# A mixture-of-experts stage that is entered in two column chunks, with its last norm and its router placed among the first experts

## The chip, the cores and the metric

The kernel runs on the 8 cores of one Trainium2 chip, one program for all of them. Each core takes half of one of four sequences with the 384 positions in front of it (1024 columns, of which 640 are kept through the later layers), so no core waits for another. The metric is the device time in microseconds (us) of the slowest core. Engines are named as in the profile: PE is TensorE (PEld its weight loads), ACT is ScalarE, DVE is VectorE, POOL is GpSimd, SP issues the DMAs.

## The reference

The input x has shape 4 x 1024 x 128. Four blocks follow each other, each of the form `x = x + layernorm(block(layernorm(x)))`:

```python
x = x + _layernorm(_L0_attn_ref(_layernorm(x), ...))   # selective state-space scan, 16 states
x = x + _layernorm(_L0_ffn_ref(_layernorm(x), ...))    # 8 experts, top 2 of them per token
x = x + _layernorm(_L1_attn_ref(_layernorm(x), ...))   # dynamic convolution, 31 taps, 16 heads
x = x + _layernorm(_L1_ffn_ref(_layernorm(x), ...))    # 6 layers of windowed attention and gated FFN
...
def _L0_ffn_ref(x, w_router, w_up, b_up, w_down, b_down):
    logits = jnp.einsum('bsd,ed->bse', x, w_router)
    top_logits, idx = jax.lax.top_k(logits, K)
    router_weights = jax.nn.softmax(top_logits, axis=-1)
    h = jnp.einsum('eud,bsd->bseu', w_up, x) + b_up[None, None]
    h = jax.nn.gelu(h, approximate=False)
    y = jnp.einsum('edu,bseu->bsed', w_down, h) + b_down[None, None]
    y_k = jnp.take_along_axis(y, idx[..., None], axis=2)
    out = jnp.einsum('bskd,bsk->bsd', y_k, router_weights)
    return out
```

Between the scan and the experts stand two norms: that of the scan's output, with x added to it, and that of the sum, which is what router and experts read.

## The kernel before

Activations lie with the 128 features on the partitions and the positions along the columns. The instructions of each engine are written out by hand in the order in which they run. Engines wait for each other by semaphores; nothing is reordered. The stages that the change touches are these.

**The scan** (`ssm_stage`) runs over 16 states. For each one DVE scans `h` over 640 columns (L383) and multiplies it by C into `hc` (L390), and PE adds `hc` into banks 6 and 7 by a product with the identity (`y_mm`, L271, 512 and 128 columns). After the last one DVE forms `x_b` in one operation on 640 columns (L399).

**The entry**: two calls of `norm_pass` on the three chunks of `WINDOW` (256, 256 and 128 columns). The first makes `x_in` (the norm of `x_b`, plus the input) and the second makes `x_a` (the norm of `x_in`). In a pass each chunk goes through PE (`centre`, L136), ACT (Square, L153), PE (`mean`, L141), ACT (Ln L158, Exp L160) and DVE (L170, or L174 and L175). All three chunks of the first pass come before the second pass on each engine.

**Weights for the layers**: `layer_vo` (16 products of 64 rows, L1467) multiplies Wv by Wo for half a layer at a time, `layer_vo_keep` (ACT, two copies of 128x512, L1482) keeps the result as `w_vo`. These parts n = 0 to 3 are spread over the end of the scan and the entry. SP loads the operands of part n + 2 when part n is done.

**The experts** (`mix_stage`): 24 steps i, 8 experts on each of three chunks of 256, 256 and 128 columns. `up(i, h)` for h = 0, 1 (L523) makes two of the four hidden tiles of 128 units in bank h, ACT takes the Gelu of each (`gelu(i, h)`, two instructions, L574), `down(i)` (L545) multiplies back. `up(i, h)` waits until `gelu(i - 1, h)` has emptied its bank. The router is `route` (PE, L506, five products of 8 columns behind four products on the mask that only keep PE busy, L107), `route_keep` (ACT, L552), `route_top` (DVE, 12 small operations, each waiting for the one before, L585 to L597), `route_exp` (ACT, L557, behind the ninth of them), `route_gates` and `gate_rest` (DVE), `gate_part` (ACT) and `gate_turn` (PE, L513). Gelu and Exp are in different function tables of ACT, so a table is loaded at each change (`gelu_set`, L911, and `exp_set`, L914).

Of the kernel before, what the change touches and what calls it, by code (L numbers as in the profile page):

```python
# [118 lines left out]
def norm_pass(nc, k, chunks, src, dst, res=None, ready=None, vo=None):  # L119
# [12 lines left out]
    def tensor(pe):  # L132
# [10 lines left out]
        if vo:  # L143
            pe.wait_ge(k.L["vo_kept"], vo)
            layer_vo(nc, k, pe, vo, 6)

    def scalar(act):
        if ready and ready(0) == k.stage_done:

            act.preload_act_table_set("natural_log_exp_and_others")  # L150
# [10 lines left out]
        if vo:  # L161
            layer_vo_keep(nc, k, act, vo, 6)
# [13 lines left out]

    return {"tensor": tensor, "scalar": scalar, "vector": vector}
# [21 lines left out]
def ssm_stage(nc, k, dram, normed):  # L199
# [22 lines left out]
    most, few = BANK, MAIN - BANK  # L222
# [10 lines left out]
    def tensor(pe):  # L233
# [54 lines left out]
        for n in range(N_ST):  # L288
# [14 lines left out]
            if n == N_ST - 2:  # L303
                layer_vo(nc, k, pe, 0, 4)
        y_mm(N_ST - 1)
        pe.wait_ge(k.L["vo_kept"], 1)
        layer_vo(nc, k, pe, 1, 4)

    def scalar(act):
# [19 lines left out]

        act.wait_ge(S["a_gap"], 2)  # L330
# [11 lines left out]
        layer_vo_keep(nc, k, act, 0, 4)  # L342
        layer_vo_keep(nc, k, act, 1, 4)

    def vector(dve):
# [52 lines left out]
        dve.wait_ge(S["a_y_mm"], N_ST)  # L398
        nc.vector.scalar_tensor_tensor(out=x_b[:, PAD:PAD + MAIN], in0=u_all[:, PRE:SLEN],  # L399
                                       scalar=avec[:, N_ST + 1:N_ST + 2], in1=k.banks[:, 6 * BANK:6 * BANK + MAIN], op0=ALU.mult,  # L400
                                       op1=ALU.add).then_inc(S["a_out"], 1)
# [17 lines left out]
    k.stage_done = (S["a_out"], 1)  # L419
# [34 lines left out]
def mix_stage(nc, k, dram, normed):  # L454
# [452 lines left out]
    def vo_keep(act, n):  # L907
        layer_vo_keep(nc, k, act, n, 2)
# [564 lines left out]
def layer_vo_keep(nc, k, act, n, first):  # L1473

    layer, part = divmod(n, 2)
    act.wait_ge(k.L["vo_done"], n + 1)
    if n >= SPILLED + 2:
        act.wait_ge(k.L["vo_stored%d" % part], 16 * (layer - SPILLED // 2))
    for half in range(2):
        head = HP * half + 4 * part  # L1480
        to = k.vo_out[:, part, half, :, :] if n >= SPILLED else k.w_vo[:, layer, head:head + 4, :]
        ins = nc.scalar.activation(to, k.bank[first + half][:, :].rearrange("p (h d) -> p h d", h=4), ACT.Copy)  # L1482
# [69 lines left out]
def layers_stage(nc, k, dram):  # L1552
# [927 lines left out]
```

## Time and profile before

| | us |
|---|---|
| median of 3 runs | 760.93 (760.22 to 760.97) |
| the profiled execution, its own time | 761.11 |
| its longest span, core 7 (first to last instruction) | 759.3 |
| its shortest span, core 6 | 756.6 |
| PE busy, core 7 | 722.4 (95% of the span) |
| cores with a stretch at half the PE clock between 77 and 82 us | 0, 2 and 7 |
| ACT, DVE, POOL busy, core 7 | 615.9, 585.6, 442.8 |

The profiled execution's time is 1.8 us more than its longest span; this rest lies before the first and after the last instruction. The time is that of the slowest core, so a stretch must be read on more than one core.

### The profile page before, as it was taken

What the parts mean: (1) busy time and instruction counts of PE and PEld (TensorE: products, weight loads), DVE (VectorE), ACT (ScalarE), POOL (GpSimd) and SP (SyncE); (2) the same over time, 40 slices, a digit from 0 to 9 for tenths busy, and PEclk for the clock granted to TensorE, in tenths of its full rate; (3) what the DMA queues carried; (4) which work ended last, traced back from release to release, by engine and by line L of the source; (5) the groups of instructions that cost most, each with busy time, mean ns of one, the idle gap of its engine ahead of it and who ended that gap; (6) DMA issues with size and microseconds to landing.
All of it is one profiled execution on the core that took longest, in us unless ns stands there. A gap on an engine that the chain in (4) does not pass through costs nothing.

```text
span 759.3 us, 16628 instructions; the slowest of 8 cores (756.6 to 759.3 us)
## 1 busy us (share of the span) xinstructions
PE 722.4 (95%) x5919; PEld 529.5 (70%) x5919; DVE 585.6 (77%) x1048; ACT 615.9 (81%) x1186; POOL 442.8 (58%) x275
## 2 busy tenths in 40 slices
PE   8778999997987999999999999999999999999997
PEld 2335777885744677777777777777777777777875
DVE  4995323588888888888888888888888888888653
ACT  5886647786466789999898998999988899989975
POOL 3882021378788776557656676657566676666320
PEclk9999999999999999999999999999999999999999
DMA  6923000003620100012000210013000200000000
GB/s 182 315 79 87 25 0 2 1 1 112 198 80 9 46 12 2 2 57 92 2 2 19 77 57 1 2 57 93 1 1 2 86 2 1 2 1 2 1 3 18
DMA packets 13766, 32.85 MB, mean 43 GB/s; under 512 B 3068, under 2 KB 5724, under 8 KB 12148
## 3 DMA queue, kind: packets, MB, share of 16 engines
q1 hardware_dynamic: 13684, 31.79, 13.0%
q8 instruction: 48, 0.79, 0.4%
q14 instruction: 34, 0.28, 0.1%
HBM read 27.26 MB, written 4.52 MB: 42 GB/s over the span
## 4 chain that ended last, share of the span: by engine, by line
PE 79%; POOL 5%; DVE 3%; issue 2%; ACT 2%; POOLq 0%; DVEq 0%; ACTq 0%
PE banks L1920 15%; PE banks L1655 13%; PE banks L1807 8%; PE banks L1898 8%; PE banks L1750 7%; PE banks L1989 6%; PE banks L523 4%; PE banks L545 4%; POOL tap_acc L868 4%; PE banks L1883 3%; PE banks L2020 3%; PE banks L1950 1%; PE banks L1731 1%; PE banks L1958 1%; DVE conv_prod L833 1%
## 5 line engine op out<-in xcount | busy, mean ns | idle before, releaser
L1708 POOL TENSOR_TENSOR qk_rot<-qk_rot,rot_b 128x1024 f32<-128x1024 f32 x60 | 142.1, 2369 | 0.1
L1863 POOL TENSOR_TENSOR prob<-prob,row_inv 128x1024 f32<-128x1024 f32 x29 | 55.2, 1903 | 148.3 <-DVE row_inv L1858 148.3
L1715 POOL TENSOR_TENSOR qk_rot<-qk_rot,rnorm 128x1024 f32<-128x1024 f32 x60 | 114.3, 1905 | 27.7 <-ACT rnorm L1679 27.7
L1920 PEld LDWEIGHTS banks<-y_t,w_vo 128*128 128x128 f32 x960 | 117.9, 191 | 15.8 <-issue 13.4
L1920 PE MATMUL banks<-y_t,w_vo 128*128 128x128 f32 x960 | 127.6, 277 | 0.4 <-DVE y_t L1626 0.3
L1655 PE MATMUL banks<-w_qk,x_a 128*128 128x512 f32 x240 | 121.5, 607 | 2.4 <-DVE rot_b L1702 2.4
L1701 DVE TENSOR_TENSOR qk_rot<-banks,rot 128x512 f32<-128x512 f32 x120 | 82.9, 691 | 22.6 <-ACT qk_sq L1661 22.2
L1661 ACT ACTIVATE qk_sq<-banks 128x512 f32<-128x512 f32 x120 | 71.7, 597 | 22.7 <-PE banks L1655 18.6
L1702 DVE TENSOR_TENSOR rot_b<-banks,rot 128x512 f32<-128x512 f32 x120 | 81.6, 680 | 0.0
L1994 ACT ACT_TABLE_LOAD x60 | 77.0, 1283 | 1.0
L1750 PE MATMUL banks<-ident,qk_rot 128*128 128x128 f32 x480 | 73.9, 278 | 3.5 <-issue 2.1
L1750 PEld LDWEIGHTS banks<-ident,qk_rot 128*128 128x128 f32 x480 | 54.8, 141 | 27.3 <-issue 25.8
L1668 DVE TENSOR_REDUCE norm_sq<-qk_sq 128x16 f32<-128x1024 f32 x60 | 72.8, 1213 | 0.8
L1623 ACT ACTIVATE q_z<-banks 64x512 f32<-64x512 f32 x120 | 70.6, 589 | 2.9 <-PE banks L1750 1.1
L1807 PE MATMUL banks<-k_t,q_z 128*64 128x64 f32 x1920 | 69.1, 225 | 2.9 <-ACT banks L1795 2.9
L1807 PEld LDWEIGHTS banks<-k_t,q_z 128*64 128x64 f32 x1920 | 60.8, 138 | 12.6 <-ACT banks L1795 8.3
L1898 PE MATMUL banks<-prob_t,x_keys 64*128 64x512 f32 x240 | 67.7, 641 | 0.1
L1989 PEld LDWEIGHTS banks<-xn,w 128*128 128x128 f32 x360 | 42.4, 179 | 23.7 <-issue 23.7
L574 ACT ACTIVATE moe_hid<-banks,evec 128x256 f32<-128x256 f32 (+1 forms) x96 | 35.8, 438 | 24.2 <-PE banks L523 23.0
L1655 PEld LDWEIGHTS banks<-w_qk,x_a 128*128 128x128 f32 x240 | 38.7, 191 | 21.8 <-issue 14.7
L1989 PE MATMUL banks<-xn,w 128*128 128x128 f32 x360 | 52.6, 283 | 0.5 <-DVE xn L1975 0.5
L1623 ACT ACTIVATE y_t<-banks 128x512 f32<-128x512 f32 x89 | 50.0, 596 | 3.3 <-PE banks L1898 2.3
(211 smaller groups left out, 1424.2 us busy)
## 6 DMA issues: line engine op xcount, KB each, us to landing
w_qk<-in_w_qk SPq DMA_DIRECT2D x6, 1024.0 KB, 5.0
vo_mem<-vo_out SPq DMA_DIRECT2D x8, 512.0 KB, 4.2
w_vo<-vo_mem SPq DMA_DIRECT2D x4, 1024.0 KB, 4.9
wv_t<-in_wv_t SPq DMA_DIRECT2D x12, 256.0 KB, 3.0
w_o<-in_w_o SPq DMA_DIRECT2D x12, 256.0 KB, 3.4
w_up<-in_w_up SPq DMA_DIRECT2D x1, 2048.0 KB
w_dn<-in_w_dn SPq DMA_DIRECT2D x1, 2048.0 KB
w<-in_w SPq DMA_DIRECT2D x6, 341.0 KB, 3.3
```

The source lines that it names most:

```text
L1623: return nc.scalar.activation(out, src, ACT.Copy)
L1655: nc.tensor.matmul(bank[j % 2][:, :], x_a[:, blk(n)], w_qk[:, layer % 2, j * BANK:(j + 1) * BANK], start=True, stop=True).then_inc(S["proj ...
L1701: nc.vector.tensor_tensor(by_half(qk_rot[:, u, part]), raw, table(0), ALU.mult)
L1702: nc.vector.tensor_tensor(by_half(rot_b[:, part]), raw[:, :, ::-1, :], table(2 * DH), ALU.mult).then_inc(S["crossed%d" % j], 1)
L1708: nc.gpsimd.tensor_tensor(both, both, rot_b[:, side * INNER:(side + 1) * INNER], ALU.add).then_inc(S["rope%d" % side], 1)
L1715: nc.gpsimd.tensor_tensor(heads, heads, rnorm[:, u, side * HEADS:(side + 1) * HEADS].unsqueeze(2).broadcast_to([P, HEADS, DH]), ALU.mult). ...
L1750: ins = nc.tensor.transpose(turn_bank(u, 1 + j)[:, m * P:(m + 1) * P], qk_rot[:, u, (4 * j + m) * P:(4 * j + m + 1) * P], ident[:, :])
L1807: ins = nc.tensor.matmul(scores[64 * hpl:64 * hpl + 64, (2 * hpp + w2) * 2 * WIN:(2 * hpp + w2 + 1) * 2 * WIN], q_z[:, u, hp, w, :, :].rea ...
L1898: ins = nc.tensor.matmul(out_bank(u, w2)[:, :], x_keys[64 * w2:64 * w2 + 64, g % 3, wb, :], prob_t[64 * w2:64 * w2 + 64, wb, :, :].rearran ...
L1920: ins = nc.tensor.matmul(out_bank(u, 6)[:, 0:BLK], w_vo[:, layer % 2, HP * r + hp, :], y_t[:, i, :], start=(i == 0), stop=(i == HEADS - 1))
L1989: ins = nc.tensor.matmul(to[0:m, j * BLK:(j + 1) * BLK], w1[:, s, col + r:col + r + m], xn[:, :], start=True, stop=True)
L1994: act.preload_act_table_set(name)
```

## The change

The entry is made in two chunks of 256 and 384 columns (`ENTRY`) in place of three, and the engines alternate between the two norms of the two chunks. It begins before the scan is over: the last `hc`, the last `y_mm` and `x_b` are cut into the same two chunks. `layer_vo` 1 is cut in halves that stand on both sides of the last `y_mm`, and DVE in place of ACT keeps parts 1, 2 and 3. The last norm of the second chunk leaves the entry: its `centre` stands behind `up(0, 0)`, its square behind `gelu(0, 0)`, its `mean` behind `up(0, 1)` and its Ln and Exp behind `gelu(0, 1)`, with a table load on each side. The router's products stand behind `up(1, 1)` and `route_keep` behind `gelu(1, 1)`; the four products on the mask are gone.

```diff
+ENTRY = [(0, 2 * P), (2 * P, MAIN - 2 * P)]
...
+    def tensor(pe):
+        pe.wait_ge(k.L["vo_kept"], 1)
+        centre(pe, 0, 0)
+        layer_vo(nc, k, pe, 1, 0, range(2, 4))
+        variance(pe, 0, 0)
+        centre(pe, 0, 1)
+        pe.wait_ge(scanned[0], 2)
+        layer_vo(nc, k, pe, 2, 6)
+        centre(pe, 1, 0)
+        variance(pe, 0, 1)
+        variance(pe, 1, 0)
+        pe.wait_ge(k.L["vo_kept"], 3)
+        layer_vo(nc, k, pe, 3, 6)
+
+    def scalar(act):
+        square(act, 0, 0)
+        log(act, 0, 0)
+        root(act, 0, 0)
+        square(act, 0, 1)
+        square(act, 1, 0)
+        log(act, 0, 1)
+        root(act, 0, 1)
+        log(act, 1, 0)
+        root(act, 1, 0)
+
+    def vector(dve):
+        layer_vo_keep(nc, k, dve, nc.vector.tensor_copy, 1, 0)
+        added(dve, 0)
+        layer_vo_keep(nc, k, dve, nc.vector.tensor_copy, 2, 6)
+        scaled(dve, 0)
+        added(dve, 1)
+        layer_vo_keep(nc, k, dve, nc.vector.tensor_copy, 3, 6)
+        scaled(dve, 1)
...
+        pe.wait_ge(S["a_scan"], N_ST)
+        layer_vo(nc, k, pe, 1, 0, range(2))
         y_mm(N_ST - 1)
-        pe.wait_ge(k.L["vo_kept"], 1)
-        layer_vo(nc, k, pe, 1, 4)
...
     def route(pe):
         pe.wait_ge(k.G["moe_loaded"], 96)
-        pe.wait_ge(k.L["const_loaded"], 32)
-        pe.wait_ge(k.N["n_rstd"], normed + len(WINDOW))
-        keep_busy(nc, pe, k.mask[:, 0, :], bank[3], 4)
-        pe.wait_ge(k.N["n_out"], normed + len(WINDOW))
-        pe.wait_ge(k.L["vo_kept"], 4)
+        pe.wait_ge(k.N["n_out"], normed + len(ENTRY))
...
+        if i == 0:
+            pe.wait_ge(k.G["moe_loaded"], 96)
+            pe.wait_ge(k.L["vo_kept"], 2)
+            pe.wait_ge(k.N["n_out"], normed + 1)
...
     def tensor(pe):
-        route(pe)
         up(pe, 0, 0)
+        k.last_centre(pe)
         up(pe, 0, 1)
+        k.last_variance(pe)
         up(pe, 1, 0)
         up(pe, 1, 1)
+        route(pe)
         down(pe, 0)
...
     def scalar(act):
         gelu_set(act)
         gelu(act, 0, 0)
+        k.last_square(act)
         gelu(act, 0, 1)
-        route_keep(act)
+        exp_set(act)
+        k.last_log(act)
+        k.last_root(act)
+        gelu_set(act)
         gelu(act, 1, 0)
         gelu(act, 1, 1)
+        route_keep(act)
         exp_set(act)
         route_exp(act)
         gelu_set(act)
...
-            normed = k.norm_outs
-            parts.append(norm_pass(nc, k, WINDOW, window(k.x_in), window(k.x_a), vo=3))
+            normed = k.norm_outs + 2
+            parts.append(entry_norms(nc, k, done))
```

In `entry_norms` the first argument behind the engine is the norm (0 makes `x_in`, 1 makes `x_a`) and the next is the chunk. `n_out` counts DVE's results in the order of `vector`: `added(0)`, `scaled(0)`, `added(1)`, `scaled(1)`. The first `up` waits for the third of them (`normed + 1`, where `normed` is the count at the entry plus 2), the router for the fourth.

On ACT, from the end of the entry to the first Gelu behind the router; `moe_hid` is the Gelus' result, `nsq` and `nrstd` are the norms'. Before:

```order
L160 ACTIVATE nrstd<-nrstd 128x128
L1482 ACTIVATE w_vo<-banks 128x512 x2
L911 ACT_TABLE_LOAD
L574 ACTIVATE moe_hid<-banks,evec 128x256 x4
L552 ACTIVATE logits<-banks 128x40
L574 ACTIVATE moe_hid<-banks,evec 128x256 x4
L914 ACT_TABLE_LOAD
L557 ACTIVATE top<-top 128x5
L911 ACT_TABLE_LOAD
```

Now:

```order
L1002 ACT_TABLE_LOAD
L665 ACTIVATE moe_hid<-banks,evec 128x256 x2
L196 ACTIVATE nsq<-banks 128x384
L665 ACTIVATE moe_hid<-banks,evec 128x256 x2
L1005 ACT_TABLE_LOAD
L204 ACTIVATE nrstd<-banks,eps 128x384
L208 ACTIVATE nrstd<-nrstd 128x384
L1002 ACT_TABLE_LOAD
L665 ACTIVATE moe_hid<-banks,evec 128x256 x4
L643 ACTIVATE logits<-banks 128x40
L1005 ACT_TABLE_LOAD
L648 ACTIVATE top<-top 128x5
```

Three norm instructions and two table loads moved in between the Gelus of the first expert and those of the second, and the logits moved behind these.

On PE at the same place; `w_up` is the experts' first product, `w_dn` their second. Before:

```order
L1467 MATMUL banks<-w_o,wv_t 128x128 x8
L107 MATMUL banks<-mask 128x512 x4
L506 MATMUL banks<-w_router,x_a 128x8 x5
L523 MATMUL banks<-x_a,w_up 128x256 x8
L545 MATMUL banks<-moe_hid,w_dn 128x256 x4
```

Now:

```order
L1565 MATMUL banks<-w_o,wv_t 128x128 x8
L612 MATMUL banks<-x_a,w_up 128x256 x2
L192 MATMUL banks<-x_in,centre 128x384
L612 MATMUL banks<-x_a,w_up 128x256 x2
L200 MATMUL banks<-nsq,mean 128x384
L612 MATMUL banks<-x_a,w_up 128x256 x4
L591 MATMUL banks<-w_router,x_a 128x8 x5
L636 MATMUL banks<-moe_hid,w_dn 128x256 x4
```

The first `up` stands right behind the last part of the layers' weights, and the router's products between `up(1, 1)` and `down(0)`.

On DVE, from the last `hc` to the router. Now (before there stand one `hc`, one `x_b`, the pairs of L174 and L175 for three chunks and three of L170):

```order
L478 TENSOR_TENSOR hc<-h,banks 128x256
L478 TENSOR_TENSOR hc<-h,banks 128x384
L488 SCALAR_TENSOR_TENSOR x_b<-u_norm,avec,banks 128x256
L488 SCALAR_TENSOR_TENSOR x_b<-u_norm,avec,banks 128x384
L1580 COPY w_vo<-banks 128x512 x2
L213 TENSOR_TENSOR nout<-banks,nrstd 128x256
L214 TENSOR_TENSOR x_in<-nout,u_full 128x256
L1580 COPY w_vo<-banks 128x512 x2
L219 TENSOR_TENSOR x_a<-banks,nrstd 128x256
L213 TENSOR_TENSOR nout<-banks,nrstd 128x384
L214 TENSOR_TENSOR x_in<-nout,u_full 128x384
L1580 COPY w_vo<-banks 128x512 x2
```

The copies of `w_vo` came to DVE, and `x_in` of the second chunk stands behind `x_a` of the first.

## Rows read from the trace of the kernel before

**Rows 1.** Span and mean granted PE clock of two of the cores

```profile
core 3: 757.4 us, clock 0.996
...
core 7: 759.3 us, clock 0.992
```

**Rows 2.** Timeline of PE, core 7: start, duration, instructions, idle before

```profile
63.79 1.35 PE L271 MATMUL banks<-hc,ident 128*128 128x512 f32 x4 [0.79 <-DVE hc L390]
65.06 1.16 PE L1467 MATMUL banks<-w_o,wv_t 64*128 64x128 f32 x16
...
75.39 1.02 PE L107 MATMUL banks<-mask 128*128 128x512 bf16 x4 [0.77 <-ACT nrstd L160]
76.37 1.25 PE L506 MATMUL banks<-w_router,x_a 128*128 128x8 f32 x10
77.48 5.41 PE L523 MATMUL banks<-x_a,w_up 128*128 128x256 f32 x16
82.72 1.89 PE L545 MATMUL banks<-moe_hid,w_dn 128*128 128x256 f32 x8
84.44 1.89 PE L523 MATMUL banks<-x_a,w_up 128*128 128x256 f32 x8
...
89.72 0.45 PE L513 MATMUL banks<-ident_bf,gate 128*24 128x128 bf16 x5
```

**Rows 3.** Timeline of PE, core 3, and its last `down` of the stage

```profile
77.48 4.03 PE L523 MATMUL banks<-x_a,w_up 128*128 128x256 f32 x16
81.35 1.89 PE L545 MATMUL banks<-moe_hid,w_dn 128*128 128x256 f32 x8
...
88.35 0.45 PE L513 MATMUL banks<-ident_bf,gate 128*24 128x128 bf16 x5
...
168.34 1.16 PE L545 MATMUL banks<-moe_hid,w_dn 128*128 128x128 f32 x8
```

**Rows 4.** One stretch of core 7: busy by engine, then granted clock, DMA share, GB/s

```profile
77.90:81.30 3.40, 3.40 (x10) 2.69 (x9) 0.00 (x0) 1.28 (x4) 0.00 (x0) 0.50 0.00 0
```

**Rows 5.** Timeline of PE, core 7, the last `down` of the stage

```profile
169.70 1.16 PE L545 MATMUL banks<-moe_hid,w_dn 128*128 128x128 f32 x8
```

**Rows 6.** Timeline of DVE, core 7

```profile
61.33 1.55 DVE L383 TENSOR_TENSOR_SCAN h<-banks,h_pre,dbu 128x640 f32<-128x640 f32 x1
62.91 0.82 DVE L390 TENSOR_TENSOR hc<-h,banks 128x640 f32<-128x640 f32 x1
65.17 0.88 DVE L399 SCALAR_TENSOR_TENSOR x_b<-u_norm,avec,banks 128x640 f32<-128x640 f32 x1 [1.44 <-PE banks L271]
69.44 0.42 DVE L174 TENSOR_TENSOR nout<-banks,nrstd 128x256 f32<-128x256 f32 x1 [3.39 <-ACT nrstd L160]
```

**Rows 7.** Timeline of ACT, core 7

```profile
60.20 0.80 ACT L341 ACTIVATE banks<-decay,a_neg 128x640 f32<-128x640 f32 x1 [0.53 <-DVE h L383]
...
68.49 0.47 ACT L158 ACTIVATE nrstd<-banks,eps 128x256 f32<-128x256 f32 x1 [0.41 <-PE banks L141]
68.99 0.42 ACT L160 ACTIVATE nrstd<-nrstd 128x256 f32<-128x256 f32 x1
...
76.24 1.28 ACT L911 ACT_TABLE_LOAD   x1
```

**Rows 8.** Timeline of ACT, core 3

```profile
80.22 0.20 ACT L552 ACTIVATE logits<-banks 128x40 f32<-128x40 f32 x1
80.69 1.70 ACT L574 ACTIVATE moe_hid<-banks,evec 128x256 f32<-128x256 f32 x4 [0.26 <-PE banks L523]
...
85.23 0.84 ACT L574 ACTIVATE moe_hid<-banks,evec 128x256 f32<-128x256 f32 x2
```

**Rows 9.** Timeline of DVE, core 3: the router's first and ninth operation

```profile
80.52 0.20 DVE L585 TENSOR_REDUCE top<-logits 128x5 f32<-128x40 f32 x1 [4.93 <-ACT logits L552]
...
82.37 0.16 DVE L594 TENSOR_TENSOR top<-top 128x5 f32<-128x5 f32 x1
```

**Rows 10.** The page's DMA issues: median us to landing at the end

```profile
w_o<-in_w_o SPq DMA_DIRECT2D x12, 256.0 KB, 3.4
```

More of the change, by code:

```diff
@@ L175, in vector, with entry_norms, centre, square @@
                 nc.vector.tensor_tensor(dst(at, n), k.nout[:, at:at + n], res(at, n), ALU.add).then_inc(N["n_out"], 1)
+    return {"tensor": tensor, "scalar": scalar, "vector": vector}
+ENTRY = [(0, 2 * P), (2 * P, MAIN - 2 * P)]
+def entry_norms(nc, k, scanned):
+    N, bank, x_a, x_b, x_in = k.N, k.bank, k.x_a, k.x_b, k.x_in
+    base, links = k.norm_outs, k.norm_links
+    k.norm_outs, k.norm_links = base + 4, links + 2
+    turn = lambda kind, c: base + 2 * kind + c
+    bare = lambda c: slice(ENTRY[c][0], sum(ENTRY[c]))
+    cols = lambda c: slice(PAD + ENTRY[c][0], PAD + sum(ENTRY[c]))
+    centred = lambda c: bank[4 + c][:, 0:ENTRY[c][1]]
+    spread = lambda c: bank[2][:, 0:ENTRY[c][1]] if c else bank[4][:, 2 * P:2 * P + ENTRY[c][1]]
+    def centre(pe, kind, c):
+        pe.wait_ge(*((N["n_out"], turn(0, c) + 1) if kind else (scanned[0], c + 1)))
+        src = x_in if kind else x_b
+        nc.tensor.matmul(centred(c), k.centre[:, :], src[:, cols(c)], start=True, stop=True).then_inc(N["n_cen"], 1)
+    def square(act, kind, c):
+        act.wait_ge(N["n_cen"], turn(kind, c) + 1)
+        nc.scalar.activation(k.nsq[:, bare(c)], centred(c), ACT.Square).then_inc(N["n_sq"], 1)
+    def variance(pe, kind, c):
+        pe.wait_ge(N["n_sq"], turn(kind, c) + 1)
+        nc.tensor.matmul(spread(c), k.mean[:, :], k.nsq[:, bare(c)], start=True, stop=True).then_inc(N["n_var"], 1)
+    def log(act, kind, c):
+        act.wait_ge(N["n_var"], turn(kind, c) + 1)
+        nc.scalar.activation(k.nrstd[:, bare(c)], spread(c), ACT.Ln, bias=k.eps[:, 0:1]).then_inc(N["n_log"], 1)
+    def root(act, kind, c):
+        act.wait_ge(N["n_log"], turn(kind, c) + 1)
+        nc.scalar.activation(k.nrstd[:, bare(c)], k.nrstd[:, bare(c)], ACT.Exp, scale=-0.5).then_inc(N["n_rstd"], 1)
+    def added(dve, c):
+        dve.wait_ge(N["n_rstd"], turn(0, c) + 1)
+        ch = Chain(dve, N["n_link"], links + c)
+        ch.link(nc.vector.tensor_tensor(k.nout[:, bare(c)], centred(c), k.nrstd[:, bare(c)], ALU.mult))
+        nc.vector.tensor_tensor(x_in[:, cols(c)], k.nout[:, bare(c)], k.u_full[:, PRE + ENTRY[c][0]:PRE + sum(ENTRY[c])],
+                                ALU.add).then_inc(N["n_out"], 1)
+    def scaled(dve, c):
+        dve.wait_ge(N["n_rstd"], turn(1, c) + 1)
+        nc.vector.tensor_tensor(x_a[:, cols(c)], centred(c), k.nrstd[:, bare(c)], ALU.mult).then_inc(N["n_out"], 1)
+    def tensor(pe):
[29 more added lines that the diff above has]
+        scaled(dve, 1)
+    k.last_centre, k.last_square = lambda pe: centre(pe, 1, 1), lambda act: square(act, 1, 1)
+    k.last_variance, k.last_log, k.last_root = lambda pe: variance(pe, 1, 1), lambda act: log(act, 1, 1), lambda act: root(act, 1, 1)
@@ L328, in b_keep, with act_copy @@
             nc.scalar.activation(b_rep[:, n % 2, :], k.banks[:, b_bank(n) * BANK:(b_bank(n) + 2) * BANK], ACT.Copy).then_inc(S["a_b"], 1)
+        def act_copy(out, src):
+            return nc.scalar.activation(out, src, ACT.Copy)
         act.wait_ge(S["a_gap"], 2)
@@ L397, in vector @@
         by_c(N_ST - 1)
[L398 to L401, printed above, removed]
+        for c, (at, n) in enumerate(ENTRY):
+            dve.wait_ge(S["a_y_mm"], N_ST + c)
+            nc.vector.scalar_tensor_tensor(out=x_b[:, PAD + at:PAD + at + n], in0=u_all[:, PRE + at:PRE + at + n],
+                                           scalar=avec[:, N_ST + 1:N_ST + 2], in1=bank[6 + c][:, 0:n], op0=ALU.mult,
+                                           op1=ALU.add).then_inc(S["a_out"], 1)
     def gpsimd(pool):
@@ L1470, in layer_vo, with layer_vo_keep @@
         ins.then_inc(k.L["vo_done"], 1)
-def layer_vo_keep(nc, k, act, n, first):
+def layer_vo_keep(nc, k, eng, copy, n, first):
     layer, part = divmod(n, 2)
-    act.wait_ge(k.L["vo_done"], n + 1)
+    eng.wait_ge(k.L["vo_done"], n + 1)
     if n >= SPILLED + 2:
-        act.wait_ge(k.L["vo_stored%d" % part], 16 * (layer - SPILLED // 2))
+        eng.wait_ge(k.L["vo_stored%d" % part], 16 * (layer - SPILLED // 2))
     for half in range(2):
@@ L1481, in layer_vo_keep @@
         to = k.vo_out[:, part, half, :, :] if n >= SPILLED else k.w_vo[:, layer, head:head + 4, :]
-        ins = nc.scalar.activation(to, k.bank[first + half][:, :].rearrange("p (h d) -> p h d", h=4), ACT.Copy)
+        ins = copy(to, k.bank[first + half][:, :].rearrange("p (h d) -> p h d", h=4))
     ins.then_inc(k.L["vo_kept"], 1)
```

40 lines of the change are left out of this document (18 added, 22 removed).

## The prediction

> **What bounds the kernel now.** I read the cores' spans first, because the time is that of the slowest core. Core 7 takes 759.3 us at a mean clock of 0.992, core 3 takes 757.4 us at 0.996 [rows 1]. Then I laid the timelines of PE on these two cores beside each other at the place of the change. On both the first `up` starts at 77.48. Its 16 rows (each product of f32 is two rows) are followed by `down(0)` at 81.35 on core 3 and at 82.72 on core 7 [rows 2, 3]. The stretch of core 7 from 77.9 to 81.3 shows a granted clock of 0.50, so PE ran at 1.2 GHz there and not at 2.4 [rows 4]. What PE had done before the clock fell: it idled 0.77 us, ran the products on the mask, and then the router's products of 8 columns [rows 2]. Cores 0, 2 and 7 have such a stretch here, and these are the cores with the longest spans.
>
> From the first `up` to the turning of the gates (`gate_turn`) PE has hardly a gap: on core 3 it comes at 88.35, on core 7 at 89.72 [rows 2, 3]. From there the stage runs as one piece: from `gate_turn` to the last `down` it is 79.99 us on core 3 and 79.98 on core 7 [rows 2, 3, 5]. So `gate_turn` is the mark at which I measure the change. What it comes later or earlier, the end comes later or earlier, apart from where the half clock falls in later stages, which this change does not touch.
>
> **The prices.** Four products of 256 columns (8 rows) start 1.72 us before what follows them [rows 2], so one of 256 columns holds PE 0.43 us, one of 384 (in proportion) 0.65. The last `y_mm` has 640 columns, which is 1.08 by that price, and its reader on DVE starts 1.38 after it [rows 2, 6]: the tail from PE to a reader is 0.30. DVE takes 0.42 for 256 columns and 0.82 for 640 [rows 6], so 0.55 for 384; `x_b` takes 0.88 for 640 [rows 6], so 0.48 for 256 by the same slope. ACT takes 0.47 for Ln and 0.42 for Exp on 256 columns and 0.80 for Exp on 640 [rows 7]; for 384 I take 0.58 and 0.53 (bounds 0.42 and 0.80). A square of 256 I take as 0.42, like Exp. A table load takes 1.28 [rows 7]. A wait between engines costs 0.02 to 0.1.
>
> **The new entry, to the first `up`** (clock of core 7; the last scan ends at 62.88 [rows 6]).
> - PE now has half of `layer_vo` 1 in front of the last `y_mm`: 8 of the 16 rows that take 1.16 [rows 2], 62.92 to 63.50. `hc` of chunk 0 is ready at 63.33, so this half costs 0.15. `y_mm` to 64.23 with tail, `x_b` of chunk 0 to 64.71 (before: 66.05 for all, [rows 6]).
> - First norm of chunk 0: `centre` read at 65.5, square to 65.9, `mean` read at 66.7, Ln to 67.2, Exp to 67.65, two operations on DVE to 68.55. `layer_vo` 1's second half, `centre` of chunk 1 and `layer_vo` 2 (1.16) fill PE meanwhile, to 68.2, so they are hidden by the wait for `x_in`. The copies of `layer_vo_keep` 1 are new on DVE. No row shows one; the nearest are 0.42 for 256 and 0.82 for 640 columns [rows 6], so two of 512 lie between 0.84 and 1.64, I take 1.3. From 65.95 they end at 67.25, before `added(0)` could start at 67.65. At 1.64 they would still cost nothing, nor can they gain anything, as nobody waits for ACT here.
> - Second norm of chunk 0: `centre` at 68.6, read at 69.3. `variance(0, 1)` (384 columns) stands in front of `variance(1, 0)`, and ACT does Ln and Exp of (0, 1), from 70.0, before those of (1, 0). With 0.58, 0.53, 0.47 and 0.42, and about 0.15 off for overlap of instructions that don't depend on each other, ACT ends at 71.9.
> - The first `up` waits for the third count of `n_out`. DVE counts in program order, so this is not `x_a` of chunk 0 (72.3) but `x_in` of chunk 1 behind it: two operations of 0.55. **First `up` at 73.5**, against 77.48: 4.0 earlier. The filler on the mask and the router in front of it are 2.1 of that.
> - `layer_vo` 3 needs its operands. SP issues them when `layer_vo` 1 is done, at 66.0, the second about 0.4 later, and a load lands 3.4 after its issue [rows 10]: 69.8. PE comes to it at 70.3. Late by up to 2 us it would still cost nothing, since the first `up` waits until 73.5 anyway.
>
> **From the first `up` to `gate_turn`.** Now ACT sets the pace, because Ln, Exp and two table loads stand between the Gelus of `up(0)` and those of `up(1)`.
> - `up(0, 0)` (0.87) is read at 74.7, its Gelus end at 75.5 (a pair is 0.84, [rows 8]). `up(0, 1)` is behind `centre(1, 1)` (0.65), read at 76.2; Gelus to 77.05. The square (0.5) lies in ACT's gap between.
> - Table 78.35, Ln and Exp of 384 columns 79.5, table 80.8. The four Gelus of `up(1)` take 1.70 [rows 8], to 82.5. Logits 0.20 to 82.65.
> - From the end of the logits (80.42) to that of DVE's ninth operation (82.53) it is 2.11 [rows 8, 9], so 84.75; Exp of the gates 0.2, table 1.28: `gelu(2, 0)` starts at 86.3. Before it started at 85.23 on core 3 [rows 8].
> - `up(3, 0)` waits for the end of that pair: 87.2. `up(3, 1)` waits for the next pair: 88.1, and ends at 88.95. **`gate_turn` at 88.95**, against 88.35 on core 3: 0.6 later where the clock stays full.
>
> PE has slack in it: the router runs from 80.1 (DVE's `scaled(1)` at 79.5 takes 0.55) to 81.2 (it held PE 1.11 before, 76.37 to 77.48 [rows 2]), then `down(0)`, `up(2)` and `down(1)` at 1.72 each end at 86.4, 0.8 before `up(3, 0)` may start.
>
> **The clock.** Before, it fell after an idle gap of 0.77 and the router [rows 2]. The changed kernel has two weaker places: 71.3 to 73.5, 2.2 us idle with no filler, and 78.4 to 81.2, 1.7 idle and then the router's short products. The half clock cost PE 1.8 in the `up`s of core 7 (16 rows in 5.24, against 3.44 by price). If the second place brings it in, it falls on `down(0)`, `up(2)` and `down(1)`. 0.8 of the 1.8 goes into the slack and `up(3)` follows without a wait: 86.4 + 1.8 + 1.72 = 89.9. That is 0.2 later than core 7 before (89.72). Three cores of eight had it before; I expect at least as many now.
>
> The Trainium skill ("TensorE: Matmul & The Clock Gate", section "Why this matters for your kernels") says that idle gaps between bursts of products bring the clock back to half, and this trace agrees that a gap stands before the fall. By that rule the change, which takes the filler away and has longer gaps, is the more exposed one. The sum is 0.2 with the fall, and the rival with a clock that stays full, below, is what the change would give without it.
>
> **The sum.** The slowest core goes from 89.72 to 89.9 at the mark, so the profiled execution from 761.11 (span 759.3) to 761.3. The median before is 0.18 below that execution: **761.1**. The change gains 4.0 at the first `up` and gives it back in ACT's chain (two table loads 2.56, Ln and Exp 1.1, the Gelus behind them). Ends: the unknown prices (384 columns on ACT and DVE in seven places of the chain, 0.1 each) make 0.7 to either side.
>
> **The rivals.**
> 1. *The clock stays full at the experts on all cores that matter.* Against it: the gaps grow. For it: on five of eight cores it stayed full before. Then the slowest core goes from 89.72 to 88.95: 0.8 less, 760.1.
> 2. *The chain of ACT is shorter than I sum it and PE stays the bound*, with a full clock. If `gelu(2, 0)` starts at 85.5 or before, `gate_turn` is at 86.4 + 1.72 = 88.1: 1.6 less, 759.3, and the change shows as faster. For it: my prices for 384 columns are only bounded. Against it: it needs both 0.8 off the chain and rival 1.
> 3. *Slower: the clock falls at the first gap, 71.3 to 73.5.* Then the chain itself is hit, since `up(0, 0)`, `centre(1, 1)` and `up(0, 1)` stand in it with 2.4 us of PE work. At half clock they add up to 2.4, `gate_turn` is up to 91.35, 1.6 later than 89.72, and up to 762.7; with part of the work hit some 0.4 later. It decides for slower from 91.25 on, so only if nearly all of it is hit, or the chain is also longer by its unknown prices. For it: 2.2 us without any product is the longest gap here. I put it at 762.0.
>
> **How the numbers follow.** My forecast 0.63 (own range 760.2 to 762.0), rival 1 0.13, rival 2 0.10, rival 3 0.14. About 0.2% (1.5 us) is what a measurement of this kernel can tell from no change. Faster by more: rival 2 and a little of rival 1, 0.14. Slower by more: half of rival 3 and the long end of the forecast, 0.11. Within: 0.75. The range leaves out the outer half of rivals 2 and 3: 759.5 to 762.4.
>
> **What would show it.** Right: the first `up` at 73 to 74 behind `x_in` of chunk 1; ACT nearly without idle from the first Gelu to `gelu(2, 0)` at about 86; PE idle in front of the router and of `up(3, 0)`; a clock of 0.50 on some cores between 80 and 86, with `gate_turn` near 89.9 on them and near 89.0 on the others; 80.0 from there to the last `down`. Wrong: PE without idle from `down(0)` on would mean that ACT is not the bound (rival 2). A clock of 0.50 at 74 to 78 would be rival 3. A distance from `gate_turn` to the last `down` that is not 80.0 would break the step that carries the mark to the end.

## The result and the profile after

The changed kernel takes 765.02 us (median of 4 runs, from 764.36) against 760.58 for the kernel before; the ratio is 1.0052, with a 95% interval of 1.0038 to 1.0066. It is 4 us slower. One of the four runs (877.12) was disturbed, four of its cores taking 859 to 875 us; such runs count in the medians given here and below, but in no ratio and no mean of spans, and the median of the other three is 764.39, which is also the profiled execution. I had forecast 761.1, a range up to 762.4, and gave 0.11 to slower. The time lies outside the range and on the other side of the 0.2% mark.

Spans and mean granted clock of the cores, kernel after (before: [rows 1]):

```profile
core 0: 758.0 us, clock 0.995
...
core 4: 762.6 us, clock 0.990
```

Now the timeline of PE on core 4, the slowest (start, duration, instructions, idle before). It answers to [rows 2, 3]:

```profile
71.23 1.16 PE L1565 MATMUL banks<-w_o,wv_t 64*128 64x128 f32 x16
74.41 2.05 PE L612 MATMUL banks<-x_a,w_up 128*128 128x256 f32 x4 [2.02 <-DVE x_in L214]
...
82.74 1.25 PE L591 MATMUL banks<-w_router,x_a 128*128 128x8 f32 x10 [1.69 <-DVE x_a L219]
83.85 3.04 PE L636 MATMUL banks<-moe_hid,w_dn 128*128 128x256 f32 x8
86.69 2.55 PE L612 MATMUL banks<-x_a,w_up 128*128 128x256 f32 x8
...
92.62 0.45 PE L598 MATMUL banks<-ident_bf,gate 128*24 128x128 bf16 x5
```

PE sits idle 2.02 us ahead of the first `up`, and 1.69 ahead of the router. After each, the products take longer than on core 0, shown further down: the first four rows of `up` 2.05 (1.10 there), the eight of `down(0)` 3.04 (1.97 there). Two stretches of core 4 show why (the third number from the end is the granted clock; compare [rows 4]):

```profile
74.40:77.80 3.40, 3.39 (x7) 2.44 (x8) 1.07 (x2) 0.86 (x3) 0.00 (x0) 0.50 0.26 81
84.60:88.00 3.40, 3.40 (x10) 2.64 (x9) 2.51 (x13) 2.52 (x5) 0.00 (x0) 0.50 0.00 0
```

Both run at 1.2 GHz. Core 0 shows the same program with the clock full all through. Its PE timeline:

```profile
71.61 1.16 PE L1565 MATMUL banks<-w_o,wv_t 64*128 64x128 f32 x16 [0.87 <-DMA w_o<-in_w_o]
73.86 1.10 PE L612 MATMUL banks<-x_a,w_up 128*128 128x256 f32 x4 [1.08 <-DVE x_in L214]
...
80.53 1.25 PE L591 MATMUL banks<-w_router,x_a 128*128 128x8 f32 x10 [1.62 <-DVE x_a L219]
81.63 1.97 PE L636 MATMUL banks<-moe_hid,w_dn 128*128 128x256 f32 x8
...
87.32 1.99 PE L612 MATMUL banks<-x_a,w_up 128*128 128x256 f32 x8 [0.26 <-ACT moe_hid L665]
89.24 0.45 PE L598 MATMUL banks<-ident_bf,gate 128*24 128x128 bf16 x5
```

and its chain, the work that each step waited for, in order of time (start, us, what):

```profile
72.22 0.42 DVE x_a L219
72.65 0.48 DVE nout L213
73.15 0.57 DVE x_in L214
...
73.86 1.10 PE banks L612 x4
...
77.36 1.28 ACT L1005
78.65 0.59 ACT nrstd L204
79.27 0.52 ACT nrstd L208
79.81 1.28 ACT L1002
81.10 1.57 ACT moe_hid L665 x4
...
85.13 1.28 ACT L1002
86.42 0.85 ACT moe_hid L665 x2
87.32 1.99 PE banks L612 x8
```

So the chain is the forecast one: `x_in` of chunk 1 behind `x_a` of chunk 0 on DVE, the first `up`, and then ACT with its two table loads, up to the wait of `up(3, 0)` for `gelu(2, 0)`.

Cores begin a little apart, so I count from the end of each core's last scan (62.92 on core 0, 63.49 on core 4) from here on. The positions of `gate_turn` in the two profiled executions fall into a few values:

| | `gate_turn` after the last scan | cores |
|---|---|---|
| before, clock full | 25.5 | 1, 3, 4, 5, 6 |
| before, one fall | 26.8, 26.9, 27.2 | 7, 2, 0 |
| after, clock full | 26.3 | 0 |
| after, second fall only | 27.5 | 1, 7 |
| after, first fall only | 28.0 | 5 |
| after, both falls | 29.1 to 29.2 | 2, 3, 4, 6 |

"First fall" is the one behind the idle stretch ahead of the first `up`, "second" the one around the router. The order alone costs 0.86, the second fall 1.15, the first 1.65, both 2.8. Counted like this, core 4 stands 2.3 behind core 7 of before at this mark. Its scan ended 0.6 later (63.49 against 62.88; over all cores of both kernels the scan ends between 62.2 and 63.5), and the stages behind `gate_turn` add 0.4: together the 3.3 between the spans of 762.6 and 759.3.

### The profile page after: what moved, and what is told of

It reads as the page before. It is cut to its first block, busy times and chain, and to the rows that moved or that the text cites. A ratio compares the mean times of both kernels' runs of the same rounds, so it can differ in the third digit from the quotient of the medians.

```text
span 762.6 us, 16598 instructions; the slowest of 8 cores (758.0 to 762.6 us)
## 1 busy us (share of the span) xinstructions
PE 722.6 (95%) x5907; PEld 529.8 (69%) x5907; DVE 590.1 (77%) x1053; ACT 614.9 (81%) x1176; POOL 443.0 (58%) x275
## 4 chain that ended last, share of the span: by engine, by line
PE 78%; POOL 5%; DVE 3%; ACT 2%; issue 2%; POOLq 0%; DVEq 0%; ACTq 0%
PE banks L2018 15%; PE banks L1753 13%; PE banks L1905 8%; PE banks L1996 8%; PE banks L1848 7%; PE banks L2087 6%; PE banks L636 4%; PE banks L612 4%; POOL tap_acc L959 4%; PE banks L1981 3%; PE banks L2118 3%; PE banks L2048 1%; PE banks L1829 1%; PE banks L2056 1%; DVE conv_prod L924 1%
## 5 line engine op out<-in xcount | busy, mean ns | idle before, releaser
L1848 PEld LDWEIGHTS banks<-ident,qk_rot 128*128 128x128 f32 x480 | 54.5, 141 | 27.3 <-issue 25.8
```

Of the source, the lines that this page charges most:

```text
L1848: ins = nc.tensor.transpose(turn_bank(u, 1 + j)[:, m * P:(m + 1) * P], qk_rot[:, u, (4 * j + m) * P:(4 * j + m + 1) * P], ident[:, :])
```

## The experiments

Theory A: PE's idle stretches bring the clock down, and this is most of the loss. Theory B: ACT's longer chain is the loss. The kernels were run in three groups, each with its own runs of the kernel before, to which its ratios refer. The mean core span is the mean over all cores of the runs. It is 757.6 to 757.7 for the kernel before in all three groups, and 760.2 for the changed kernel (three runs). The mean over the runs of the longest of the eight is 759.0 before and 763.0 after.

| kernel | median, before | ratio (95%) | mean core span | cores with first, second fall in the profile | `gate_turn` |
|---|---|---|---|---|---|
| first gap filled | 763.21, 760.79 | 1.0030 (1.0020 to 1.0041) | 759.4 | 0, 4 | 26.3; 27.5 |
| router gap filled | 761.96, 760.79 | 1.0016 (1.0007 to 1.0026) | 758.7 | 6, 0 | 26.3; 27.5 to 28.0 |
| both filled | 761.99, 760.79 | 1.0009 (1.0000 to 1.0018) | 758.5 | 0, 0 | 26.3 |
| before, no filler | 762.82, 760.79 | 1.0020 (1.0009 to 1.0031) | 759.3 | 8 of 8 (one place) | 26.8 to 28.5 |
| both filled, x_in first | 760.58, 760.90 | 0.9993 (0.9984 to 1.0002) | 757.4 | 0, 0 | 25.5 (one core 25.8) |
| norm in the entry | 759.85, 760.90 | 0.9979 (0.9969 to 0.9988) | 756.4 | 0, 0 | 24.65 |
| one more table pair | 764.16, 760.90 | 1.0039 (1.0026 to 1.0052) | 760.9 | 0, 0 | 28.9 |
| router move alone | 760.70, 760.90 | 0.9996 (0.9987 to 1.0004) | 757.4 | 0 | 25.5 |
| x_in first, no filler | 762.55, 760.77 | 1.0022 (1.0013 to 1.0032) | 758.9 | 0, 8 | 26.7; 28.35 |
| norm in the entry, no filler | 761.67, 760.77 | 1.0004 (0.9995 to 1.0013) | 757.0 | 0, 5 | 24.4; 26.1 |
| norm in the entry, less filler | 759.48, 760.77 | 0.9982 (0.9973 to 0.9991) | 756.4 | 0, 0 | 24.4 (one core 25.5) |

**First gap filled.**

```diff
+        pe.wait_ge(k.L["const_loaded"], 32)
+        keep_busy(nc, pe, k.mask[:, 0, :], bank[3], 9)
         pe.wait_ge(k.L["vo_kept"], 3)
         layer_vo(nc, k, pe, 3, 6)
```

> The changed kernel with nine products on the mask (bf16, 512 columns, results not used) in front of layer_vo 3, so that PE has no idle stretch ahead of the first up. Times are counted from the end of the last scan. Theory A (the clock): the 2.0 us without a product ahead of the first up bring the clock to half in the ups on five of eight cores, and this is most of what the change lost. Then no core shows a clock of 0.50 between the first up and the second (first up still at 10.9), down(0) is at 18.7 on every core instead of 20.3 on five of them, and gate_turn is at 27.5 at the latest, 1.6 before the 29.1 of the changed kernel: about 763 us. Theory B (the chain of ACT with its two extra table loads costs the time, the clock would fall anyway): the time stays within 0.5 us of the changed kernel's 765.0, with 0.50 in the ups as before.

The PE timeline of core 3, which still has the second fall:

```profile
70.70 2.11 PE L107 MATMUL banks<-mask 128*128 128x512 bf16 x9
72.74 1.16 PE L1567 MATMUL banks<-w_o,wv_t 64*128 64x128 f32 x16
73.98 1.10 PE L614 MATMUL banks<-x_a,w_up 128*128 128x256 f32 x4
...
80.66 1.33 PE L593 MATMUL banks<-w_router,x_a 128*128 128x8 f32 x10 [1.62 <-DVE x_a L219]
81.84 3.58 PE L638 MATMUL banks<-moe_hid,w_dn 128*128 128x256 f32 x8
```

The four rows of `up` take 1.10 again and no core falls there. Theory A holds, with its number (763). The first `up` is not later (10.92 to 10.94 on all cores), so the nine products lie wholly inside a wait.

**Router gap filled.**

```diff
     def route(pe):
         pe.wait_ge(k.G["moe_loaded"], 96)
+        pe.wait_ge(k.L["const_loaded"], 32)
+        keep_busy(nc, pe, k.mask[:, 0, :], bank[3], 8)
         pe.wait_ge(k.N["n_out"], normed + len(ENTRY))
```

> The changed kernel with eight products on the mask (results not used) between up(1, 1) and the router's products. Theory A (the clock): the fall in down(0) and up(2), seen on six of eight cores, is brought by the idle 1.7 us and the router's short products. With the filler it is gone or on fewer cores, and gate_turn is at 27.97 at the latest (what a core with the first fall alone shows) instead of 29.1: about 764 us. Theory B (the chain of ACT): gate_turn can't come before 26.3 on any core, and as ACT is the bound there the time changes by less than 0.5 us from the changed kernel's 765.0.

There is no second fall on any core, and `gate_turn` is at 28.0 at the latest, as expected. The time, 761.96, is 3 below the changed kernel, where I expected 1. The entry explains 1.1 of it (29.1 to 28.0). The rest lies in later stages: from the last `down` to the end the cores with a first fall need 588.0 to 588.3 here (core 3 589.3), and the cores with both falls in the changed kernel 589.8 to 590.3. There the clock falls again on every core of both programs, between 172 and 192 us, between 234 and 250 us, or in both stretches. But the kernel before varies by as much without any fall in the entry: its five such cores need 588.0 (core 6, no later fall) to 589.6. So the runs do not show that a fall in the entry decides where later ones hit, and the other 2 us are not explained.

The first falls of this run matter for a later point. `layer_vo` 3, which stands ahead of the first `up`, came late on core 6 and not on core 7:

```profile
71.53 1.16 PE L1567 MATMUL banks<-w_o,wv_t 64*128 64x128 f32 x16 [0.60 <-DMA w_o<-in_w_o]
74.04 2.04 PE L614 MATMUL banks<-x_a,w_up 128*128 128x256 f32 x4 [1.35 <-DVE x_in L214]
...
73.13 1.10 PE L614 MATMUL banks<-x_a,w_up 128*128 128x256 f32 x4 [2.02 <-DVE x_in L214]
```

Core 6 fell with its wait cut in two, and core 7 (the last row) did not fall with the whole of it.

**Both filled.** Both edits together.

> The changed kernel with both fillers. Theory A (the clock): no core shows a clock of 0.50 from the last scan to gate_turn, gate_turn is at 26.3 on all eight cores, against 26.8 on the slow cores and 25.5 on the others before the change: 760.1, 0.5 below the kernel before, if falls in later stages are as often as before. Theory B (the chain of ACT costs the 4 us): at least 763.

PE on core 0:

```profile
74.17 1.10 PE L616 MATMUL banks<-x_a,w_up 128*128 128x256 f32 x4
...
80.78 1.25 PE L595 MATMUL banks<-w_router,x_a 128*128 128x8 f32 x10
81.89 1.97 PE L640 MATMUL banks<-moe_hid,w_dn 128*128 128x256 f32 x8
...
87.64 1.99 PE L616 MATMUL banks<-x_a,w_up 128*128 128x256 f32 x8 [0.33 <-ACT moe_hid L669]
```

No core falls in the entry, and `gate_turn` stands at 26.3 on all eight. The changed kernel was 1.0052, this one is 1.0009: the fillers return 0.43% (some 3.3 us), and the clock is thus most of the loss. In the entry they return 2.8 on the cores with both falls; what they return beyond that lies in later stages. What stays is the order's own 0.86. PE still waits for ACT in front of `up(3, 0)`, so Theory B names what bounds the rest. Its time fell into two groups, 760.8 to 761.0 and 762.0 to 762.2, a difference that arises later than the entry and that I did not trace.

**Before, no filler.** The four products on the mask are taken out of the kernel before.

```diff
         pe.wait_ge(k.N["n_rstd"], normed + len(WINDOW))
-        keep_busy(nc, pe, k.mask[:, 0, :], bank[3], 4)
```

> The kernel before without its four products on the mask ahead of the router, nothing else changed. Theory A (idle stretches bring the clock down, a filler keeps it): the first up comes at 13.6 instead of 14.6 after the last scan, as the filler's 1.0 is gone, but the clock falls to 0.50 in the ups on most cores instead of on three, and gate_turn is at 25.8 to 26.2 on them: the time is within 1 us of the kernel before. A rival on the filler (it only costs its 1.0 us and the clock would fall no more often without it): gate_turn at 24.5 where the clock is full and at 25.8 on three cores, 1.0 below the kernel before.

PE on core 0:

```profile
76.54 1.25 PE L505 MATMUL banks<-w_router,x_a 128*128 128x8 f32 x10 [1.74 <-ACT w_vo L1481]
77.65 5.49 PE L522 MATMUL banks<-x_a,w_up 128*128 128x256 f32 x16
```

My step was wrong: the first `up` stays at 14.6 on six cores, where I expected it to move to 13.6, and comes at 15.3 and 15.4 on the other two, whose router's products were slowed too. The router waits for ACT's copies into `w_vo`, and the filler lay wholly inside that wait. What the filler bought was the clock: without it all eight cores fall in place of three, `gate_turn` comes at 26.8 to 27.1 on six of them and at 28.5 on the two worst, and the kernel is 0.2% slower. So the filler's removal alone, with nothing else changed, costs time.

**Both filled, x_in first.** "Both filled" with five products in place of nine ahead of `layer_vo` 3. DVE makes `x_in` of chunk 1 ahead of `x_a` of chunk 0, since the first `up` waits for both.

```diff
         layer_vo_keep(nc, k, dve, nc.vector.tensor_copy, 2, 6)
-        scaled(dve, 0)
         added(dve, 1)
+        scaled(dve, 0)
```

> The changed kernel with both fillers (five products in front of layer_vo 3, eight in front of the router) and one swap on DVE: x_in of chunk 1 is made before x_a of chunk 0, not behind it. Times count from the end of the last scan. If DVE's program order sets the first up, as my prediction's step says, x_in of chunk 1 is ready at 9.6 and x_a at 10.1, the first up starts at 10.1 instead of 10.93, the whole chain of ACT moves with it, and gate_turn comes at 25.5 on all cores instead of 26.3: 0.8 below the kernel with both fillers, mean core span 757.7. Rival: ACT's table load (it ends at 10.6) or PE's other work holds the chain, and gate_turn stays within 0.2 of 26.3.

The first `up` comes at 10.12 ("both filled": 10.93) and `gate_turn` at 25.5, both 0.8 earlier. That confirms the chain DVE, first `up`, ACT. Core 0 stands at 25.8, since its `w_o` load came 0.38 late. The ratio, 0.9993 (0.9984 to 1.0002), cannot be told from no change.

**Norm in the entry.** The kernel just described, with two moves more. The last norm goes back ahead of the Gelus, so that it needs no table pair of its own; the router follows `up(0)`.

```diff
     def tensor(pe):
-        up(pe, 0, 0)
         k.last_centre(pe)
-        up(pe, 0, 1)
+        up(pe, 0, 0)
         k.last_variance(pe)
+        up(pe, 0, 1)
+        route(pe)
         up(pe, 1, 0)
         up(pe, 1, 1)
-        route(pe)
...
     def scalar(act):
-        gelu_set(act)
-        gelu(act, 0, 0)
         k.last_square(act)
-        gelu(act, 0, 1)
-        exp_set(act)
         k.last_log(act)
         k.last_root(act)
         gelu_set(act)
+        gelu(act, 0, 0)
+        gelu(act, 0, 1)
+        route_keep(act)
```

> Like the kernel with the swap, but the last norm of chunk 1 stays in the entry (its Ln and Exp ahead of the first table load of Gelu, so two table loads fewer) and the router stands behind up(0, 1). Theory (ACT's two extra table loads and the norm between the Gelus are what the changed kernel's gain was paid back with): the first Gelu comes 3.3 later, at 14.5 from the end of the last scan, but gelu(2, 0) already at 21.1 instead of 22.6, and gate_turn at 24.3: mean core span 1.2 below the kernel with the swap, 0.9 below the kernel before. Rival (it does not matter where the norm stands, since ACT has the same norm to do and PE waits either way): gate_turn at 25.5 as with the swap.

ACT on core 3, and then PE of the same core:

```profile
75.62 0.58 ACT L204 ACTIVATE nrstd<-banks,eps 128x384 f32<-128x384 f32 x1 [1.00 <-PE banks L200]
76.23 0.52 ACT L208 ACTIVATE nrstd<-nrstd 128x384 f32<-128x384 f32 x1
76.77 1.28 ACT L1006 ACT_TABLE_LOAD   x1
78.07 1.57 ACT L669 ACTIVATE moe_hid<-banks,evec 128x256 f32<-128x256 f32 x4
```

```profile
84.30 1.89 PE L640 MATMUL banks<-moe_hid,w_dn 128*128 128x256 f32 x8
86.03 1.89 PE L616 MATMUL banks<-x_a,w_up 128*128 128x256 f32 x8
```

`up(3, 0)` no longer waits for ACT, and `gate_turn` is at 24.65 on all cores (24.3 expected). The ratio is 0.9979 (0.9969 to 0.9988): 0.2%, some 1.6 us, faster than before, and 0.73% or 5.5 us less than the changed kernel. The two chunks do gain time once the norm does not cost two table loads and the gaps are covered. Norm and router moved together here, so the 0.86 that `gate_turn` gains over "both filled, x_in first" (25.51 to 24.65) is not divided between them.

**One more table pair.** "Both filled", with a Gelu table and an Exp table more between Ln and Exp of the last norm. The router's filler is longer, to cover the longer wait.

```diff
         k.last_log(act)
+        gelu_set(act)
+        exp_set(act)
         k.last_root(act)
```

> The changed kernel with both fillers (20 products in front of the router, because the wait there is longer), and one more pair of table loads of ACT (Gelu and back) between the Ln and the Exp of the last norm. It doubles the suspected cost. If ACT's chain is the bound from the first Gelu to gate_turn, each load costs its full 1.28: gate_turn at 28.9 instead of 26.3 on all cores, mean core span 2.56 above the kernel with both fillers. If PE has part of it as its own, less than 1.8 is seen.

ACT on core 2:

```profile
79.36 1.28 ACT L1006 ACT_TABLE_LOAD   x1
80.65 1.28 ACT L1009 ACT_TABLE_LOAD   x1
...
82.48 1.28 ACT L1006 ACT_TABLE_LOAD   x1
```

`gate_turn` moves from 26.32 to 28.89: 2.57, which is two loads of 1.28 in full, on every core. The mean span goes up by 2.4. So ACT's chain sets the pace in the new order, and each load in it is paid whole.

**Router move alone.** In the kernel before, the router goes behind `up(1, 1)` and `route_keep` behind `gelu(1, 1)`; its waits and the filler stay ahead of `up(0, 0)`.

```diff
     def tensor(pe):
-        route(pe)
+        pe.wait_ge(k.N["n_rstd"], normed + len(WINDOW))
+        keep_busy(nc, pe, k.mask[:, 0, :], bank[3], 4)
+        pe.wait_ge(k.N["n_out"], normed + len(WINDOW))
+        pe.wait_ge(k.L["vo_kept"], 4)
         up(pe, 0, 0)
...
         up(pe, 1, 1)
+        route(pe)
```

> The kernel before with one part of the change alone: the router's products behind up(1, 1) and route_keep behind gelu(1, 1); entry in three chunks and the filler as before. The first up comes at 13.0 instead of 14.6 from the end of the last scan, but the first Gelu waits for its table until 14.65. If ACT's chain bounds from there, gelu(2, 0) starts at 22.0 and gate_turn comes at 24.6 to 24.9 where the clock is full, 0.6 to 0.9 before 25.46: mean core span 756.8. Rival: moving the router behind the Gelus delays the gates by as much as PE gains, gate_turn at 25.3 or later and no gain.

PE on core 2:

```profile
76.34 4.05 PE L519 MATMUL banks<-x_a,w_up 128*128 128x256 f32 x16
80.23 1.18 PE L502 MATMUL banks<-w_router,x_a 128*128 128x8 f32 x10
```

The router's 1.1 is saved ahead of the first `up` (13.49, from 14.60) and paid again behind it, because PE has no gap there: `gate_turn` at 25.50 (I had 24.6 to 24.9) against 25.47, as the rival said. But no core falls at the experts, where three did before: the short products now stand between long ones and not behind a gap, while the wait of 0.77 and the four products on the mask are still there. The ratio of 0.9996 (0.9987 to 1.0004) shows no gain.

**x_in first, no filler.** The changed kernel with DVE's swap alone.

> The changed kernel with the swap on DVE alone (x_in of chunk 1 ahead of x_a of chunk 0), no filler. The idle stretch ahead of the first up shrinks from 2.0 to about 1.2 us, the one in front of the router stays at 1.7. Theory A (the longer idle stretch ahead of the first up brings the first fall): 0.50 in the ups on at most one or two cores instead of five; the fall in down(0) and up(2) stays on about half of the cores. gate_turn at 25.5 without a fall and at 26.7 with the second: mean core span about 758.2, median about 761.5, that is 3.5 below the changed kernel with no product added. Rival (an idle stretch of 1.2 is as bad, only a filler helps): falls in the ups on four cores or more and a median of 763 or above.

PE on core 7:

```profile
73.06 1.10 PE L612 MATMUL banks<-x_a,w_up 128*128 128x256 f32 x4 [1.22 <-DVE x_a L219]
...
79.73 1.25 PE L591 MATMUL banks<-w_router,x_a 128*128 128x8 f32 x10 [1.62 <-DVE x_a L219]
80.83 3.66 PE L636 MATMUL banks<-moe_hid,w_dn 128*128 128x256 f32 x8
```

The first gap is 1.22 in place of 2.02, and no core falls there. The second fall comes on all eight cores, where I expected half, and the median is 762.55, where I expected 761.5. The swap alone takes the ratio from 1.0052 to 1.0022, which is 2.3 us: 0.8 of it is order, and the rest goes with the first fall.

**Norm in the entry, with no filler and with less.** The same order as "norm in the entry", with the fillers of 5 and 8 products left out, and cut to 3 and 5.

> The fastest kernel so far (last norm in the entry, router behind up(0, 1), x_in of chunk 1 ahead of x_a of chunk 0) without both fillers. Theory A: idle stretches of about 1 us ahead of the up and about 2.3 around the router bring falls back on half of the cores or more, mean core span 0.5 to 1.5 above the one with fillers, median 760 to 761. Rival (the gain is that of the order, the fillers do nothing here): mean core span within 0.2 of the 756.4 with fillers.

> The same with shorter fillers: three products in place of five in front of layer_vo 3, five in place of eight in front of the router. In the fastest kernel the first filler makes centre(1, 1) late by 0.25 and the second holds the router by 0.6. If these delays are in the chain, gate_turn comes at 24.3 to 24.5 instead of 24.65. If the Gelus' chain covers them, it stays at 24.65. In both cases the time is within 0.5 us of the fastest kernel's 759.0 to 759.8.

Without filler five cores fall, in `up(1)`. Here is PE on core 1:

```profile
77.34 1.25 PE L591 MATMUL banks<-w_router,x_a 128*128 128x8 f32 x10 [1.05 <-DVE x_a L219]
78.81 3.66 PE L612 MATMUL banks<-x_a,w_up 128*128 128x256 f32 x8 [0.21 <-ACT moe_hid L665]
```

These stand at 26.1, the others at 24.43, and the kernel is even with before. With 3 and 5 products none falls, `gate_turn` is at 24.43 on seven cores, and the ratio is 0.9982 (0.9973 to 0.9991), the same gain as with the longer fillers. These had held `gate_turn` back by 0.2, so they did not lie wholly inside a wait. The eighth core, 5, stands at 25.5 because a load was late:

```profile
72.67 1.16 PE L1567 MATMUL banks<-w_o,wv_t 64*128 64x128 f32 x16 [1.24 <-DMA w_o<-in_w_o]
```

Set `gate_turn`, as a mean over the cores of the profiled execution, beside the change of the mean span. The changed kernel is 2.2 later at the mark and 2.5 to 2.6 longer; "both filled" 0.3 and 0.8 to 0.9; "norm in the entry" 1.4 earlier and 1.2 to 1.3 shorter. The entry carries most of the changed kernel's loss and of the last one's gain; the 0.1 to 0.6 that it does not carry lie outside it and are not traced.

## Why the prediction was wrong, point by point

- **The first `up`** was forecast at 10.6 behind the scan's end, behind `x_in` of chunk 1, and came at 10.93 with that releaser. Of the 4.0 gained there 3.67 is real. The prices for 384 columns held: Ln 0.59 where I had 0.58, Exp 0.52 where I had 0.53, as read from core 0.
- **ACT's chain** held: `gelu(2, 0)` at 86.3, measured 86.42 on core 0. With a full clock `gate_turn` was forecast 26.07 behind the scan's end; it is 26.32. "One more table pair" shows that this chain is the bound. Rival 2 is thereby out.
- **The slack of 0.8** ahead of `up(3, 0)` is 0.26 idle on core 0. From the start of `down(0)` to that of `down(1)` it is 3.54 on core 0 and 5.23 on core 1, which has the second fall alone: 1.69 more, where I had 1.8. Of this 0.54 is swallowed and 1.15 reaches `gate_turn`, where I had 0.95. For core 7 of before the 1.8 was too much: I held its `up`s against the price (3.44) and not against core 3, where the same rows took 3.87 with a full clock, so the fall cost 1.37 there.
- **From `gate_turn` to the last `down`** it is 79.96 to 80.00 on every core of every kernel here, as forecast.
- **`layer_vo` 3** was forecast on time at 70.3. It was late by 0.87 on core 0, and by 0.4 to 1.0 on cores 1 and 7. This cost nothing, as forecast, but it cut the idle stretch ahead of the first `up` in two. These three are just the cores without a first fall. It is tempting to take the one for the cause of the other, but "router gap filled" speaks against it: there cores 1 and 6, with the stretch cut in two, fell, and core 7, with the whole 2.02, did not. Why a core escapes the first fall stays open. Less idle time in all did remove it: in "x_in first, no filler" no gap ahead of the first `up` is longer than 1.22 and no core falls there.
- **The step that failed is "The clock"**, with rival 3. I listed both weak places and let one of them bring in the half clock. Rival 3 had the right mechanism, the right place and even its mark (0.50 at 74 to 78), and got 0.14. Three errors made it small. First, it has no count of cores, but the time is the maximum over eight: five of eight fell at the first place and six at the second, so at least three must have both (four had). Second, I priced it alone, in place of the second fall; the two add up, 1.65 and 1.15 over the order's 0.86, to 29.1 against the 26.8 of core 7 before. That is 2.3 where I had 0.2. By itself the first fall costs 1.65 and not the 2.4 of rival 3: `gate_turn` at 28.0 (core 5), which is 90.9 on the clock of core 7 and short of the 91.25 from which rival 3 decided for slower. So rival 3 with its one fall would not have reached it either. Third, I read three of eight cores with a fall behind a gap of 0.77 as "at least as many" and kept the forecast at one fall; "before, no filler" shows that the same program without its filler falls on eight of eight. I had the data for that: the filler was the only thing in front of the router before, and the change took it away from gaps of 2.0 and 1.7.
- The rule that I cited from the Trainium skill ("TensorE: Matmul & The Clock Gate", section "Why this matters for your kernels"), that idle gaps between bursts bring the clock back to half, agrees in kind with these runs: each fall in the entry stands behind a gap, and filling the gaps of the changed kernel removed its falls. It spoke against the change and I gave it one fall. The section warns of longer gaps than any here, and where they differ the measured falls decide: they came behind gaps of 0.77 to 2.02. Nor is a gap enough by itself, as a core with 2.02 stayed at the full clock in "router gap filled", and four of eight with 1.62 did in "first gap filled"; and three cores of the kernel before fell with a filler between the gap of 0.77 and the router.

In all, the longest span of the profiled execution grew by 3.3: 2.3 from the entry, 0.6 from a later end of the scan on that core, and 0.4 in later stages. Over the runs the longest span grew by 4.0; what exceeds the entry's 2.3 there is not traced. My range ended at 762.4, which is 2.6 below the median and 2.0 below the profiled execution.

## What to carry to other kernels

Where one program runs on several cores and the slowest counts, ask of a clock fall what it costs if it hits every weak place at once, and not how likely it is on one core. Products that only keep PE busy are free while they lie wholly inside a wait, so before you take them out or lengthen a wait, look up what PE does in the gap; and look first for the order that needs no gap. Work that another function table needs should stand ahead of the first load of the next table (here it gained time when it moved there together with the router): in a chain that ACT bounds, each load is paid in full.

## What the runs showed of the hardware that was not expected

- The same program with the same gap falls on some cores and not on others: ahead of the first `up` on five of eight in the changed kernel and on six of eight in "router gap filled". The late `w_o` load does not tell them apart. It stood with no fall on cores 0, 1 and 7 of the one, and with a fall on cores 1 and 6 of the other.
- 8 or 9 products of 512 bf16 columns (1.9 to 2.1 us) in a gap removed every fall at that place in the profiled executions, and 3 and 5 were enough where the gaps were shorter. The four of the kernel before, behind a gap of 0.77, left three falls; without them there were eight.
- Ten rows of 8 columns (the router, 1.25) behind a gap do not keep the clock up: with 1.62 idle ahead of them all eight cores fell in "x_in first, no filler" and four in "first gap filled". Between long products they do no harm ("router move alone").
- A fall can last about twice as long: on core 6 of "x_in first, no filler" the granted clock is 0.50 in each stretch of 2 us from 80 to 86, on core 0 only from 82 to 84, with 0.87 and 0.78 beside it. `gate_turn` is at 28.35 on core 6 against 26.67 on the others, and at 28.5 against 26.8 to 27.1 in "before, no filler". What decides it stays open.
